# Attention score buffers that run on over the round ends, with one wait per step and the last transposes two steps later

### What is the reference?

```python
scores = jnp.einsum('bhqk,bhsk->bhqs', q, k) * scale
causal = jnp.tril(jnp.ones((S, S), dtype=bool))
scores = jnp.where(causal, scores, jnp.asarray(-jnp.inf, dtype=scores.dtype))
attn = jax.nn.softmax(scores, axis=-1)
attn_out = jnp.einsum('bhqs,bhsk->bhqk', attn, v)
...
# second layer: the same without the mask, and
expert_out = jnp.einsum('bsd,edf->bsef', x, W_experts) + b_experts
moe_out = jnp.einsum('bsef,bse->bsf', expert_out, combine)
return attn_out + moe_out
...
x = _layernorm(x + _L0_attn_ref(x, ...), axis=-1)
x = _layernorm(x + _L0_ffn_ref(x, ...), axis=-1)
```

### What was edited?

In each step TensorE waits once, for both halves of quad `n`, and then issues both score pairs and the values. The score buffer number runs on from round to round (three rounds are unrolled in TensorE's and ScalarE's loops, since three times NH is a multiple of three), which replaces `before`. The transposes of a round's last query tile come after the first two steps of the next round. In layer 1 VectorE masks the first two quads of the next round between the last copy and the last normalise.

```diff
--- before.py
+++ after.py
@@ -64,20 +64,14 @@
 MARGIN = 1 + 1 / 64
 NSC = 3
 NPR = 8
+TURNS = 3
+EARLY = 2
 N_BLOCKS = B * NT
 
 
 def at(r, per, c):
 
     return (r + 1) * per + c
-
-
-def before(u, n, ring):
-
-    if u >= ring:
-        return u - ring + 1
-    last = max(v for v in range(n) if v % ring == u % ring)
-    return last + 1 - n
 
 
 def rounds(k, engine, n):
@@ -673,7 +667,10 @@
     quads = [(t, kb) for t in range(NT) for kb in range((t + 1) * SUB if causal else NKB)]
     NQ = len(quads)
     NH = 2 * NQ
+    assert TURNS * NH % NSC == 0 and NH % NPR == 0
+    first_quad = [min(n for n, (t, _) in enumerate(quads) if t == u) for u in range(NT)]
     last_quad = [max(n for n, (t, _) in enumerate(quads) if t == u) for u in range(NT)]
+    first_of_chunk = [min(n for n, (_, kb) in enumerate(quads) if kb // SUB == c) for c in range(NT)]
 
     last_of_chunk = [max(n for n, (_, kb) in enumerate(quads) if kb // SUB == c) for c in range(NT)]
     R = B * NG
@@ -799,39 +796,37 @@
                 pe.sem_inc(o_turned, NT)
                 pe.wait_ge(ones_set, 2)
 
-                def scores(r, u):
+                def scores(r, turn, u):
 
                     n, half = u // 2, u % 2
                     t, kb = quads[n]
                     w0 = off(t, kb)
-                    if kb == 0 and half == 0:
+                    if n == first_quad[t] and half == 0:
                         pe.wait_ge(q_loaded[t], at(r, 16 * NQD, 16 * NQD))
-                    if t == (kb // SUB if causal else 0) and kb % SUB == 0 and half == 0:
+                    if n == first_of_chunk[kb // SUB] and half == 0:
                         pe.wait_ge(kv_loaded[kb // SUB], at(r, 16 * NKD, 16 * NKD))
-
-                    pe.wait_ge(probs_ready, at(r, NH, before(u, NH, NSC)))
+                    sc = 2 * ((turn * NH + u) % NSC)
                     for e in range(2):
                         rows = slice(e * PAIR, e * PAIR + ROWS + 1)
-                        last = nc.tensor.matmul(ps[:, 2 * (u % NSC) + e, w0:QT], kst[rows, half, kb * P:(kb + 1) * P],
+                        last = nc.tensor.matmul(ps[:, sc + e, w0:QT], kst[rows, half, kb * P:(kb + 1) * P],
                                                 qst[rows, half, t * QT + w0:(t + 1) * QT], start=True, stop=True)
                     last.then_inc(scores_ready, 1)
 
                 def values(r, n):
                     t, kb = quads[n]
                     w0 = off(t, kb)
-                    if kb == 0:
+                    if n == first_quad[t]:
 
                         pe.wait_ge(o_read, at(r, OSTEPS * NT, OSTEPS * (t - 1)))
-                    pe.wait_ge(probs_ready, at(r, NH, 2 * n + 2))
                     if causal and kb >= SUB * t:
                         pe.wait_ge(masked, at(r, 2 * NKB, 2 * kb + 2))
                     for j in range(G):
                         last = nc.tensor.matmul(ps[32 * j:32 * j + VW, 6 + t % 2, w0:QT], vt[:, kb, j, :],
                                                 prob[:, (2 * n + j // 2) % NPR, j % 2, w0:QT],
-                                                start=kb == 0, stop=n == last_quad[t])
+                                                start=n == first_quad[t], stop=n == last_quad[t])
                     last.then_inc(pv_done, 1)
 
-                def turn(r, t):
+                def o_turn(r, t):
 
                     pe.wait_ge(o_copied, at(r, NT, t + 1))
                     for s in range(SUB):
@@ -839,32 +834,41 @@
                                                    k.ident[:, :])
                     last.then_inc(o_turned, 1)
 
-                def ahead(r, u, final):
+                def ahead(r, turn, u, final):
 
                     if u < NH:
-                        scores(r, u)
+                        scores(r, turn, u)
                     elif not final:
-                        scores(r + 1, u - NH)
-
-                def round_of(r, final):
-                    for n in range(NQ):
-
-                        ahead(r, 2 * n + NSC, final)
-                        if n + 1 < NQ:
-                            ahead(r, 2 * n + NSC + 1, final)
-                        values(r, n)
-                        t, kb = quads[n]
-                        if t and kb == 1:
-                            turn(r, t - 1)
-
-                    ahead(r, NH + NSC - 1, final)
-                    turn(r, NT - 1)
+                        scores(r + 1, (turn + 1) % TURNS, u - NH)
+
+                def step(r, turn, n, final=False):
+
+
+
+                    pe.wait_ge(probs_ready, at(r, NH, 2 * n + 2))
+                    for half in range(2):
+                        ahead(r, turn, 2 * n + NSC + half, final)
+                    values(r, n)
+                    if n - EARLY in last_quad:
+                        o_turn(r, last_quad.index(n - EARLY))
+
+                def rest_of_round(r, turn, final=False):
+                    for n in range(EARLY, NQ):
+                        step(r, turn, n, final)
 
                 for u in range(NSC):
-                    scores(0, u)
-                with rounds(k, mybir.EngineType.PE, R - 1) as r:
-                    round_of(r, False)
-                round_of(R - 1, True)
+                    scores(0, 0, u)
+                for n in range(EARLY):
+                    step(0, 0, n)
+                with rounds(k, mybir.EngineType.PE, R // TURNS) as i:
+                    for turn in range(TURNS):
+                        r = TURNS * i + turn
+                        rest_of_round(r, turn)
+                        for n in range(EARLY):
+                            step(r + 1, (turn + 1) % TURNS, n)
+                        o_turn(r, NT - 1)
+                rest_of_round(R - 1, 0, True)
+                o_turn(R - 1, NT - 1)
 
             @block.scalar
             def _(act):
@@ -873,17 +877,20 @@
                 nc.scalar.activation(warm[:, :], k.eps[:, 0:1], ACT.Exp).then_inc(warmed, 1)
                 act.wait_ge(warmed, 1)
 
-                with rounds(k, mybir.EngineType.Activation, B) as b:
-                    for g, n, half in ((g, n, half) for g in range(NG) for n in range(NQ) for half in range(2)):
-                        r, (t, kb) = b * NG + g, quads[n]
-                        w0 = off(t, kb)
-                        u = 2 * n + half
-
-                        act.wait_ge(pv_done, at(r, NQ, (before(u, NH, NPR) + 1) // 2))
+                def round_of(r, turn):
+                    for u in range(NH):
+                        w0 = off(*quads[u // 2])
+
+                        act.wait_ge(pv_done, at(r, NQ, (u - NPR) // 2 + 1))
                         act.wait_ge(scores_ready, at(r, NH, u + 1))
-                        sc = 2 * (u % NSC)
+                        sc = 2 * ((turn * NH + u) % NSC)
                         nc.scalar.activation(prob[:, u % NPR, :, w0:QT], ps[:, sc:sc + 2, w0:QT],
                                              ACT.Exp, scale=SCALE).then_inc(probs_ready, 1)
+
+                with rounds(k, mybir.EngineType.Activation, R // TURNS) as i:
+                    for turn in range(TURNS):
+                        round_of(TURNS * i + turn, turn)
+                round_of(R - 1, 0)
 
             @block.vector
             def _(dve):
@@ -893,10 +900,11 @@
                 dve.sem_inc(o_copied, NT)
                 dve.sem_inc(o_read, OSTEPS * NT)
 
-                def mask_diagonal(r, t):
-
-
-                    for kb in range(SUB * t, SUB * (t + 1)):
+                def mask_diagonal(r, kbs):
+
+
+                    for kb in kbs:
+                        t = kb // SUB
                         for half in range(2):
                             u = 2 * quads.index((t, kb)) + half
                             dve.wait_ge(probs_ready, at(r, NH, u + 1))
@@ -938,14 +946,16 @@
 
                     dve.wait_ge(normed, at(b, SUB * NT, SUB * (t + 1)))
 
-                def group(r, b, g, last):
+                def group(r, b, g, last, more=False):
                     for t in range(NT):
                         if causal:
-                            mask_diagonal(r, t)
+                            mask_diagonal(r, range(SUB * t if t else EARLY, SUB * (t + 1)))
                         dve.wait_ge(pv_done, at(r, NQ, last_quad[t] + 1))
 
                         dve.wait_ge(o_turned, at(r, NT, t - 1))
                         nc.vector.tensor_copy(o_sb[:, t % 2, :], ps[:, 6 + t % 2, :]).then_inc(o_copied, 1)
+                        if more and t == NT - 1:
+                            mask_diagonal(r + 1, range(EARLY))
                         normalise(r, b, g, t)
                         if last and layer == 2:
                             last_norm(r, b, t)
@@ -956,10 +966,19 @@
                 if layer == 2:
                     dve.sem_inc(ln_step, 8 * NT)
                     dve.sem_inc(normed, SUB * NT)
-                with rounds(k, mybir.EngineType.DVE, B) as b:
+                if causal:
```

(13 more changed lines are left out.)

### What did one profiled run look like?

The page is one execution under the profiler, slowest core; times in us unless marked ns, Lnnn a source line. Parts: engine busy times, 40 slices in busy tenths (PEclk is TensorE's granted clock), DMA queues, the critical chain, the costliest instruction groups (busy, mean ns, idle before and its releaser), DMA issues. The chain is left out here.

```text
span 4026.8 us, 74015 instructions
## 1 busy us (share of the span) xinstructions
PE 3772.8 (94%) x24512; PEld 1526.9 (38%) x24512; DVE 1100.5 (27%) x2838; ACT 3169.9 (79%) x3771; POOL 151.8 (4%) x172
## 2 busy tenths in 40 slices
PE   6649999999999979999989999999999999999998
PEld 5532223233323357878762222222222222222222
DVE  3333222222222258887870000100011000100001
ACT  3338999899998922222219999999999999999998
POOL 2211000000000000000000000000000000000000
PEclk9868999999999989999999999999999999999999
DMA  6663121212212123222221111110011111111110
GB/s 178 203 178 76 47 61 45 62 45 57 55 53 59 30 56 90 71 90 73 82 70 38 31 37 39 49 37 23 25 45 44 37 33 29 41 34 37 33 34 22
DMA packets 255206, 236.58 MB, mean 59 GB/s; under 512 B 156808, under 2 KB 165392, under 8 KB 254928
## 3 DMA queue, kind: packets, MB, share of 16 engines
q1 hardware_dynamic: 251920, 223.49, 21.0%
q0 software_dynamic: 3136, 11.54, 0.9%
HBM read 140.56 MB, written 94.37 MB: 58 GB/s over the span
## 5 line engine op out<-in xcount | busy, mean ns | idle before, releaser
L885 ACT ACTIVATE prob<-ps 128x1024 f32<-128x1024 f32 (+3 forms) x3328 | 2915.2, 1139 | 124.1 <-PE ps L815 119.0
L829 PE MATMUL ps<-prob,v_keys 128*17 128x512 f32 (+2 forms) x13312 | 1700.0, 583 | 32.0 <-DVE prob L904 26.6
L815 PE MATMUL ps<-q_stack,k_stack 49*128 49x512 f32 (+3 forms) x6656 | 1413.9, 473 | 64.6 <-DMA q_stack<-minus_shift 30.7
L815 PEld LDWEIGHTS ps<-q_stack,k_stack 49*128 49x128 f32 x6656 | 597.4, 186 | 1627.1 <-ACT prob L885 1515.5
L948 DVE COPY o_sb<-ps 128x512 f32<-128x512 f32 x128 | 88.5, 692 | 1592.6 <-PE ps L829 1592.6
L829 PEld LDWEIGHTS ps<-prob,v_keys 128*17 128x17 f32 x13312 | 221.7, 95 | 470.0 <-issue 392.3
L904 DVE TENSOR_TENSOR prob<-prob,mask 128x256 f32<-128x256 f32 x512 | 215.0, 441 | 544.8 <-ACT prob L885 539.9
L1371 DVE SCALAR_TENSOR_TENSOR x<-ps,comb,x 128x256 f32<-128x256 f32 x464 | 223.6, 482 | 32.6 <-PE ps L95 12.2
L95 PE MATMUL ps<-we_high,x1t_high 128*128 128x512 f32 x512 | 207.8, 406 | 7.9 <-DVE x L1371 7.9
L95 PE MATMUL ps<-we_low,x1t_high 128*128 128x512 f32 x512 | 202.3, 395 | 0.0
L1228 ACT ACTIVATE x1t_high<-ps 128x512 fp32r<-128x512 f32 x32 | 17.4, 595 | 214.7 <-PE ps L1115 214.7
(11 more groups left out here) (124 smaller groups left out, 2030.1 us busy)
## 6 DMA issues: line engine op xcount, KB each, us to landing
q_parts<-part SPq DMA_DIRECT2D x128, 256.0 KB
k_parts<-part SPq DMA_DIRECT2D x128, 256.0 KB
k_stack<-k_parts SPq DMA_DIRECT2D x256, 128.0 KB, 2.8
q_stack<-q_parts SPq DMA_DIRECT2D x256, 128.0 KB
v_ones<-v SPq DMA_DIRECT2D x128, 136.0 KB, 4.9
v_keys<-v_ones SPq DMA_DIRECT2D x128, 136.0 KB, 2.9
k_stack<-k_parts SPq DMA_DIRECT2D x256, 64.0 KB, 2.6
q_stack<-q_parts SPq DMA_DIRECT2D x256, 64.0 KB
```

The costliest lines, as they stand in the source:

```text
L815: last = nc.tensor.matmul(ps[:, 2 * (u % NSC) + e, w0:QT], kst[rows, half, kb * P:(kb + 1) * P], qst[rows, half, t * QT + w0:(t + 1) * QT] ...
L829: last = nc.tensor.matmul(ps[32 * j:32 * j + VW, 6 + t % 2, w0:QT], vt[:, kb, j, :], prob[:, (2 * n + j // 2) % NPR, j % 2, w0:QT], start= ...
L885: nc.scalar.activation(prob[:, u % NPR, :, w0:QT], ps[:, sc:sc + 2, w0:QT], ACT.Exp, scale=SCALE).then_inc(probs_ready, 1)
```

### What were the times without the change?

| | |
|---|---|
| time, median of three runs | 4015.31 us (4015.24 to 4018.52) |
| the profiled execution | 4028.52 us, span 4026.8 us |
| TensorE matmul busy | 3772.8 us (94%) |
| ScalarE busy | 3169.9 us (79%) |
| VectorE busy | 1100.5 us (27%) |
| exponentials (L885) | 2915.2 us busy in 3328 instructions, idle before them 124.1 us |
| value matmuls (L829) | 1700.0 us busy |
| score matmuls (L815) | 1413.9 us busy |
| mean granted TensorE clock | 0.965 |

### What did the forecast say?

Exponentials were taken to bound layer 2; in layer 1 ScalarE idled at narrow blocks. Savings of 20 us and 39 us, 59 in all, with the steady pace kept, gave likeliest 3,957 us, range 3,928 to 3,998.

### Did it help?

Change in run time: +0.29%.

The changed kernel takes 4028.64 us (median; 4018.79 to 4040.62) against 4018.06 us (4012.03 to 4023.47) before: ratio 1.0029, 95% interval 1.0020 to 1.0037. It is slower by about 11 us, where 3957 us was forecast.

A forecast was written before the change was run, and what follows sets the result against it.

The forecast's parts named there:

- The one wait: Every full step: exponential start 1.57 us and TensorE's step 1.65 us fit two pitches, 1.83, leaving 0.26; steady pace holds.
- Restart of the score buffers' numbering: Layer 2 round ends: score matmuls late before the next train, 1.3 us each; running ring saves 15 x 1.3 = 20 us.
- Early masks: Layer 1 round ends: ScalarE idles 4.3 us a round before narrow exponentials; 2.6 saved, 15 x 2.6 = 39 us.
- moving both: Layer 1 round ends: moving first blocks' masks and the transposes takes the normalise's wait off the chain; 2.6 of 4.3 us saved.
- The strongest way to the slower side: About 1,470 full steps: semaphore and queue latency 0.34, over 0.26 us, adds 0.08 each, 118 us; about 4,074 us; slower 0.09.

### Why was the prediction wrong?

The change was to save 59 us (20 in layer 2, 39 in layer 1) and cost 11. The main cause is in layer 1: only two of the four quads (blocks of 128 keys) of a round's first query tile are masked early, and TensorE stops at the third, whose mask waits for the late transposes. The wait was not taken away but moved, at the same size: 1.2 to 1.8 us a round end before, 1.0 to 2.1 us after. With all four masked early the changed kernel took 3987.59 us, ratio 0.9916 to the kernel before against 1.0029, 45 us less by the ratios. The second cause is the one wait per step, forecast to cost nothing: with the two separate waits put back it took 4013.44 us, ratio 0.9981, 19 us less by the ratios. Undoing either one makes the slower kernel a faster one; undoing both gives no more than the masks alone (0.9918).

By the traces, from first round end to last, layer 1 went from 1045.5 to 1051.3 us where 39 less was forecast, and layer 2 from 1779.2 to 1773.6 where 20 less was. With all four quads masked early layer 1 took 1005.2 us, 40 less than before.

Point by point:

- The one wait, forecast to be free, since TensorE's 1.65 us of work fit in a step of 1.83. This step of the sum failed. A plain step did keep its pace, with about 0.2 us to spare. But once in a tile the transposes put 0.58 us into the same queue, and 0.18 us of it comes out on ScalarE: 29.33 to 29.51 us a tile of layer 2, 0.70 us a round, and in layer 1 5.7 us over the third and fourth tiles of 15 rounds (300.3 to 303.1, and 409.2 to 412.1). With separate waits these tiles are short again; that the earlier pair, which goes out one exponential sooner, covers the transposes is how I read it. The sum went by the common step and not by the rarest thing in the queue.
- Restart of the score buffers' numbering, forecast 1.3 us in each of 15 round ends of layer 2. The size was read rightly and the gap is gone: without the one wait 118.67 to 117.34 us a round; the one wait gives 0.70 back, and the last round takes 3 us more than the others. What made the gap was mixed up: running the buffers on alone took away 0.46 us, and 0.87 was the transposes' wait for VectorE's copy, which moving them took away.
- Early masks, forecast 2.6 us a round or 39 us. The chain from the transposes through the normalise to the masks was not cut but met two quads later: the third quad's mask stands behind the normalise, and the transposes had themselves been moved behind two steps. Summed over the 15 round ends of layer 1, the tile across the round end went from 146.9 to 121.9 us, 25 us of gain, and the tile behind it from 191.0 to 214.2, 23 us of loss. With all four quads masked ahead they are 98.2 and 191.9. The step that failed is the one that took "moving both" to be enough: it named the wait, and did not follow it to the last block that needs a mask. The idle time that was aimed at, ScalarE's before the 512-wide and 256-wide exponentials, did fall, by 28.7 us from 400 to 1300 us or some 2.25 a round, but 35.1 us came up before the 1024-wide ones.
- TensorE's clock was in no term, and much of the time in question hangs on it. Rounds of layer 1 without any half clock took 67.3 to 67.6 us before (two of the 15) and 68.2 to 68.4 after (four): at full clock the changed kernel is the slower one, even in the tile across the round end (7.6 and 7.8 us before, 7.8 to 8.0 after). The 25 us of gain there is half clock that moved on: it stood for 74.8 us in that tile and 7.1 in the second one before, and 10.0 and 51.4 after. At one round end of the changed kernel TensorE idles 1.40 us before the third quad's values and is busy 2.60 of 4 us, and in the 4 us after that the mean granted clock is 0.68, which is part of them at 0.50; before the change that stretch fell on the narrow blocks, now on full ones. With all four quads masked early the wait is gone, and so is all half clock between these round ends. Fifteen rounds of before at its full-clock length would take 1010 to 1014 us, so some 32 to 36 of the 40 us that this kernel gains in layer 1 are half clock that no longer comes (an estimate). The order in this trace, in stretches of 4 us from 792: first the one with the idle time, at a granted clock of 1.00, then 0.68 and 0.89, then 1.00 again, with TensorE busy 3.46, 4.00 and 3.86 of 4 us. It never stops for more than 2.1 us between the round ends of layer 1.
- Unrolling over three rounds was in no term either. In the kernel before, with only the loops altered (TensorE's body from one round to three, ScalarE's from four to three), it costs 47 us (4018.14 to 4065.13 us, ratio 1.0117): the instruction packets on queue 8 go from 39 to 201, and in layer 2 each round with the loop's back edge takes 125 us in place of 118.67. In the changed kernel the packets are there (193) but the long rounds are not, all of layer 2 in the loop are 118.04 us. With the separate waits put back they show again, as 119.4 to 120.5 against 117.34, and layer 2 as a whole is no shorter (1774.3 us against 1773.6). So the one wait also spares something, and with four quads masked ahead it is worth nothing either way (0.9916 with it, 0.9918 without).
- The strongest way to the slower side was named as latency that lengthens every full step. Plain steps kept 1.83 us; the wait cost time in another place and about a sixth of it (19 us where 118 was named).

What stays open: why the one wait hides the stall at the back edge, and why it alone, put into the kernel before, leaves TensorE at half clock for only 13.6 us between the round ends of layer 1, where before has 81.9, and so costs nothing in all (ratio 1.0001), though it lengthens each tile. Nor does a wait of one size always bring the half clock: in the changed kernel TensorE waits 1.0 us or more for that mask at all 15 round ends, and 11 of them show it. That instructions come late at the back edge is read from the packets, the place of the stall and TensorE's 3.9 to 4.5 us of idle that the profile puts to no other engine; no run measured it by itself. The changed kernel without unrolling was not tried; buffers that run on need it, since the halves of a round are no multiple of three. Nor was it tried with the transposes put back to the round's end, so what their move costs in layer 1 is not known by itself.

### What carries over to other kernels?

A slack that was read from the plain step has to hold the rarest thing in the same queue too, here transposes of 0.58 us against 0.2 us. When work is moved ahead of a wait, follow all the work that the wait held, to the last block that needs it, or the wait is only met later. Before idle time is counted as a saving, compare passes at full clock with passes at half clock, or a slow clock is taken for a wait. And an unrolled loop is a change of its own: compare the packets of the instruction queues, and look for long passes with the period of the unrolling.

### What did the runs show of the hardware?

- With one round in TensorE's loop body (64 steps in layer 2) queue 8 has no instruction transfers from 2300 to 3800 us, in the kernel before and with the one wait alone; with three rounds there are 84 packets in that stretch in the changed kernel and 87 with the unrolling alone. ScalarE's idle time at the back edge was 4.7 to 5.3 us with the unrolling alone, and 1.4 to 2.0 us where the score buffers ran on with separate waits and the transposes had been moved; a stretch at half clock stood behind three of those four.
- The last round of layer 2 took 2.95 us more than the others in the changed kernel, with 2.18 us of ScalarE idle that the profile puts to issue. Its code lies behind both loops; before, where only TensorE's did, it took 0.94 us less than the others. No run separates this from the rest.
- TensorE falls to half clock although it never stops for long: in the changed kernel the longest stop between the round ends of layer 1 was 2.1 us, and at 11 of 15 round ends half clock followed the stretch with the mask's wait and the narrow blocks (at one of them TensorE busy 2.60 of 4 us, its longest stop 1.40 us, then a granted clock of 0.68). With that wait gone there was none at 15 round ends.
